# New order tables for five instruction streams of a Mamba block with a mixture of experts

### Which function is being tuned?

```python
# x: [16, 256, 128] float32; D_MODEL 128, D_INNER 256, D_STATE 16, 4 taps, 8 experts, FFN 512
def _mamba(x, ...):
    xi, z = jnp.split(x @ in_proj_w.T, 2, axis=-1)
    xc = silu(causal_depthwise_conv(xi, conv_w) + conv_b)
    dt, Bmat, Cmat = jnp.split(xc @ x_proj_w.T, [DT_RANK, DT_RANK + D_STATE], axis=-1)
    dt = softplus(dt @ dt_proj_w.T + dt_proj_b)
    dA = jnp.exp(dt[..., None] * -jnp.exp(A_log))
    dBx = dt[..., None] * Bmat[:, :, None, :] * xc[..., None]
    h = dA_t * h + dBx_t              # scan over the sequence, for each of 16 states
    y = einsum('bdn,bn->bd', h, C_t)  # the read-out
    return ((y + D * xc) * silu(z)) @ out_proj_w.T

x1 = x + _mamba(_layernorm(x, ln1_g, ln1_b), ...)
h = _layernorm(x1, ln2_g, ln2_b)
a = x1 + relu(h @ ffn_w1.T + ffn_b1) @ ffn_w2.T + ffn_b2
x = _layernorm(x + a)
acc = 0
for wg, wu, wd in experts:            # all 8 experts, dense
    acc = acc + (silu(x @ wg) * (x @ wu)) @ wd
return _layernorm(x + acc)
```

### Which lines change?

The five tables get new numbers, so that side operations are issued at other points of each engine's stream and of the load queue's. The set of instructions, the tiles, the semaphores, the skeleton and the `wake` matmuls are the same.

```diff
--- before.py
+++ after.py
@@ -26,48 +26,48 @@
 
 
 
-PE_AT = {"c 2": -39.2, "conv 1": -38.55, "c 3": -38.2, "z 1": -37.85, "x_proj 1": -36.85, "c 4": -35.85,
-         "dt_proj 1": -35.2, "c 5": -31.55, "c 6": -28.55, "c 7": -28.2, "c 8": -24.55, "c 9": -7.85, "c 10": -6.267,
-         "c 11": -6.133, "c 12": 4.15, "c 13": 5.8, "c 14": 8.8, "c 15": 10.8, "sum_chain": 11.68, "sum 12": 11.76,
-         "sum 13": 11.84, "sum 14": 11.92, "sum 15": 12.45, "out_proj": 12.8, "turn_h": 14.15, "ffn1 0": 14.4,
-         "ffn1 1": 14.5, "ffn1 2": 14.657, "ffn1 3": 14.714, "ffn2 0": 14.771, "ffn2 1": 14.829, "ffn2 2": 14.886,
-         "ffn2 3": 14.943, "turn_x": 15.8, "turn_y": 28.8}
-DVE_AT = {"split_bc 1": -36.55, "dt_x 1": -34.2, "scan 0": -8.2, "read 0": -7.85, "scan 1": -7.55, "scan 2": -6.85,
-          "read 1": -6.6, "scan 3": -6.5, "read 2": -6.2, "read 3": -5.55, "scan 4": -4.2, "read 4": -0.267,
-          "scan 5": -0.133, "scan 6": 0.733, "read 5": 0.867, "scan 7": 1.15, "scan 8": 2.45, "read 6": 3.7,
-          "scan 9": 3.8, "read 7": 3.9, "read 8": 4.45, "read 9": 4.8, "scan 10": 5.8, "scan 11": 6.45,
-          "scan 12": 7.15, "scan 13": 7.45, "read 10": 7.8, "read 11": 8.45, "scan 14": 8.8, "read 12": 9.1,
-          "read 13": 9.2, "read 14": 10.15, "scan 15": 10.45, "read 15": 11.1, "gate 0": 11.2, "gate 1": 11.8,
-          "norm2": 12.1, "norm2_end": 12.2, "norm3": 13.45, "norm3_end": 14.15, "split_x": 14.45, "norm4": 28.45,
-          "norm4_end": 30.45}
-ACT_AT = {"split_hi 0": -37.9, "copy_in 1": -37.8, "split_hi 1": -36.85, "aside 2": -24.85, "aside 3": -24.3,
-          "split_hi 3": -24.2, "aside 4": -24.1, "aside 5": -23.9, "scale_x": -23.8, "aside 6": -23.55,
-          "aside 7": -23.267, "aside 8": -23.133, "aside 9": -22.94, "bring 2": -22.88, "aside 10": -22.82,
-          "aside 11": -22.76, "split_hi 2": -21.55, "bring 3": -18.85, "bring 4": -17.55, "aside 12": -15.2,
-          "aside 13": -14.9, "aside 14": -14.8, "aside 15": -14.55, "bring 5": -8.55, "split_hi 4": -1.2,
-          "bring 6": 0.45, "bring 7": 0.8, "bring 8": 1.15, "bring 9": 2.15, "bring 10": 4.15, "bring 11": 5.8,
-          "split_hi 5": 6.7, "split_hi 6": 6.8, "bring 12": 6.9, "bring 13": 7.45, "bring 14": 9.15,
-          "split_hi 7": 10.1, "bring 15": 10.2, "split_down 0": 10.8, "split_down 1": 11.4, "split_down 2": 11.5,
-          "turned_h": 13.36, "split_down 3": 13.42, "relu 0": 13.48, "relu 1": 13.54, "relu 2": 14.45,
-          "relu 3": 14.8, "split_down 4": 15.15, "high_x": 15.8, "split_down 5": 16.8, "take_sum": 17.45,
-          "split_down 6": 22.8, "split_down 7": 26.8}
-POOL_AT = {"w 1": -56.85, "w 2": -55.55, "w 3": -52.267, "w 4": -52.133, "w 5": -51.32, "w 6": -51.24,
-           "add_bias": -51.16, "w 7": -51.08, "w 8": -49.6, "split_lo 0": -49.5, "w 9": -48.85, "w 10": -32.85,
-           "w 11": -32.32, "split_lo 1": -32.24, "w 12": -32.16, "w 13": -32.08, "w 14": -29.2, "w 15": -21.85,
-           "w 16": -20.55, "w 17": -19.85, "w 18": -19.55, "split_lo 2": -17.85, "w 19": -13.2, "w 20": -11.3,
-           "rsqrt 1 0": -11.2, "w 21": -11.1, "add 0": -9.2, "split_lo 3": -7.85, "add 1": -6.55, "w 22": -6.267,
-           "rsqrt 2 0": -6.133, "w 23": -5.3, "w 24": -5.2, "add 2": -5.1, "split_lo 4": -4.55, "w 25": -4.32,
-           "w 26": -4.24, "add 3": -4.16, "add 4": -4.08, "w 27": -2.55, "add 5": -0.2, "add 6": 3.8, "w 28": 4.1,
-           "add 7": 4.2, "w 29": 4.45, "add 8": 5.733, "split_lo 5": 5.867, "w 30": 6.15, "add 9": 6.45,
-           "add 10": 7.45, "add 11": 7.8, "w 31": 8.15, "split_lo 6": 10.45, "split_down 0": 12.45,
-           "split_down 1": 12.733, "split_lo 7": 12.867, "split_down 2": 13.4, "rsqrt 1 1": 13.5,
-           "split_down 3": 14.8, "residuals": 17.45, "rsqrt 2 1": 20.15, "split_down 4": 30.15,
-           "split_down 5": 31.15, "split_down 6": 31.8, "split_down 7": 37.8}
-SP_AT = {"down 0": 0.8, "store_bc 0": 1.45, "down 1": 2.4, "b 2": 2.5, "b 3": 2.733, "b 4": 2.867, "b 5": 4.15,
-         "down 2": 4.45, "tail_weights": 5.4, "b 6": 5.5, "down 3": 6.45, "b 7": 7.733, "store_bc 1": 7.867,
-         "expert 3": 8.8, "b 8": 9.8, "expert 4": 10.733, "b 9": 10.867, "down 4": 11.15, "b 10": 11.45,
-         "b 11": 12.733, "expert 5": 12.867, "b 12": 51.075, "expert 6": 51.15, "b 13": 51.225, "b 14": 52.15,
-         "down 5": 56.15, "down 6": 58.8, "expert 7": 78.733, "b 15": 78.867, "down 7": 79.45}
+PE_AT = {"c 2": -39.2, "conv 1": -38.85, "c 3": -38.2, "z 1": -36.2, "x_proj 1": -35.55, "c 4": -33.2,
+         "dt_proj 1": -32.85, "c 5": -32.55, "c 6": -31.55, "c 7": -27.55, "c 8": -24.2, "c 9": -7.85,
+         "c 10": -6.267, "c 11": -6.133, "c 12": 4.8, "c 13": 6.15, "c 14": 7.8, "c 15": 9.8, "sum_chain": 11.68,
+         "sum 12": 11.76, "sum 13": 11.84, "sum 14": 11.92, "sum 15": 12.15, "out_proj": 12.45, "turn_h": 13.8,
+         "ffn1 0": 14.1, "ffn1 1": 14.2, "ffn1 2": 14.4, "ffn1 3": 14.5, "ffn2 0": 14.68, "ffn2 1": 14.76,
+         "ffn2 2": 14.84, "ffn2 3": 14.92, "turn_x": 15.8, "turn_y": 19.8}
+DVE_AT = {"split_bc 1": -36.55, "dt_x 1": -34.55, "scan 0": -8.85, "scan 1": -7.85, "read 0": -6.55,
+          "scan 2": -6.267, "read 1": -6.133, "read 2": -5.85, "scan 3": -5.267, "read 3": -5.133, "scan 4": -4.2,
+          "scan 5": -1.85, "read 4": -0.2, "read 5": 0.4, "scan 6": 0.5, "read 6": 1.733, "scan 7": 1.867,
+          "scan 8": 2.15, "scan 9": 3.15, "read 7": 3.8, "read 8": 4.8, "scan 10": 5.15, "read 9": 5.733,
+          "scan 11": 5.867, "read 10": 6.15, "read 11": 6.45, "scan 12": 7.15, "read 12": 7.45, "scan 13": 8.15,
+          "read 13": 8.45, "scan 14": 9.4, "read 14": 9.5, "scan 15": 9.8, "read 15": 10.45, "gate 0": 10.733,
+          "gate 1": 10.867, "norm2": 11.8, "norm2_end": 12.45, "norm3": 13.8, "norm3_end": 14.15, "split_x": 14.8,
+          "norm4": 19.8, "norm4_end": 26.45}
+ACT_AT = {"copy_in 1": -37.9, "split_hi 0": -37.8, "split_hi 1": -36.55, "split_hi 3": -25.9, "aside 2": -25.8,
+          "aside 3": -25.55, "aside 4": -24.85, "aside 5": -24.6, "aside 6": -24.5, "aside 7": -23.55,
+          "aside 8": -22.94, "aside 9": -22.88, "aside 10": -22.82, "bring 2": -22.76, "aside 11": -22.267,
+          "aside 12": -22.133, "split_hi 2": -21.9, "scale_x": -21.8, "aside 13": -18.2, "bring 3": -16.55,
+          "bring 4": -15.55, "bring 5": -14.6, "aside 14": -14.5, "aside 15": -14.2, "split_hi 4": -0.55,
+          "bring 6": 0.1, "bring 7": 0.2, "split_hi 5": 1.1, "split_hi 6": 1.2, "bring 8": 2.733, "bring 9": 2.867,
+          "bring 10": 3.8, "bring 11": 4.8, "bring 12": 6.8, "bring 13": 7.15, "bring 14": 8.15, "split_hi 7": 9.1,
+          "bring 15": 9.2, "split_down 0": 10.1, "split_down 1": 10.2, "split_down 2": 10.45, "turned_h": 12.45,
+          "relu 0": 13.15, "relu 1": 13.375, "relu 2": 13.45, "split_down 3": 13.525, "relu 3": 14.8,
+          "split_down 4": 15.45, "high_x": 15.8, "split_down 5": 16.45, "take_sum": 17.15, "split_down 6": 17.45,
+          "split_down 7": 20.45}
+POOL_AT = {"w 1": -77.85, "w 2": -72.2, "w 3": -59.2, "w 4": -50.85, "w 5": -50.2, "w 6": -43.85,
+           "split_lo 0": -43.2, "w 7": -42.55, "w 8": -40.85, "w 9": -40.55, "w 10": -39.85, "split_lo 1": -36.85,
+           "w 11": -30.94, "split_lo 2": -30.88, "w 12": -30.82, "w 13": -30.76, "w 14": -30.2, "add_bias": -29.85,
+           "w 15": -28.85, "w 16": -25.267, "w 17": -25.133, "w 18": -24.267, "w 19": -24.133, "split_lo 3": -18.55,
+           "rsqrt 1 0": -17.2, "w 20": -16.85, "w 21": -16.2, "add 0": -14.85, "w 22": -14.2, "w 23": -13.55,
+           "add 1": -12.85, "rsqrt 2 0": -6.2, "add 2": -5.55, "add 3": -2.85, "w 24": -2.55, "split_lo 4": -2.32,
+           "add 4": -2.24, "split_lo 5": -2.16, "w 25": -2.08, "w 26": -0.64, "w 27": -0.58, "add 5": -0.52,
+           "w 28": -0.46, "w 29": 0.45, "add 6": 1.8, "split_lo 6": 2.45, "add 7": 3.15, "add 8": 5.45, "w 30": 7.4,
+           "add 9": 7.5, "add 10": 8.8, "add 11": 9.8, "w 31": 10.733, "split_down 0": 10.867, "split_down 1": 11.45,
+           "split_down 2": 11.8, "split_lo 7": 13.1, "residuals": 13.2, "rsqrt 1 1": 13.45, "split_down 3": 16.15,
+           "rsqrt 2 1": 20.15, "split_down 4": 25.45, "split_down 5": 28.45, "split_down 6": 43.8,
+           "split_down 7": 64.8}
+SP_AT = {"store_bc 0": 1.4, "b 2": 1.5, "b 3": 2.45, "b 4": 4.15, "b 5": 5.8, "b 6": 6.68, "tail_weights": 6.76,
+         "b 7": 6.84, "down 0": 6.92, "store_bc 1": 7.68, "expert 3": 7.76, "b 8": 7.84, "down 1": 7.92, "b 9": 8.15,
+         "down 2": 8.45, "down 3": 10.4, "b 10": 10.5, "b 11": 12.15, "expert 4": 13.45, "down 4": 15.8,
+         "b 12": 21.375, "b 13": 21.45, "expert 5": 21.525, "down 5": 96.075, "expert 6": 96.15, "expert 7": 96.225,
+         "down 6": 97.4, "b 14": 97.5, "b 15": 97.8, "down 7": 98.8}
 
 
 def placed(table, start, end):
```

### What did one profiled run look like?

One profiled execution on the slowest core, in us unless ns is written; L12 is line 12 of the kernel. 1 busy time (PEld: TensorE's weight loads), 2 busy tenths in 40 slices (PEclk: granted clock), 3 DMA queues, 4 the chain that ended last, 5 costly groups with the idle time before them and its releaser, 6 DMA issues.

```text
span 149.7 us, 2794 instructions; the slowest of 8 cores (148.8 to 149.7 us)
## 1 busy us (share of the span) xinstructions
PE 140.2 (94%) x938; PEld 119.1 (80%) x938; DVE 108.5 (72%) x196; ACT 100.7 (67%) x195; POOL 92.5 (62%) x83
## 2 busy tenths in 40 slices
PE   7997869889989999999999999999999999999990
PEld 5575737454555989999999995899999999999990
DVE  0566799999997995798988985460665566557643
ACT  4867999999999999983566490137456447564520
POOL 4110379999999998999999999935133003030102
PEclk9999999999999999999999999999999999999999
DMA  5793478953793512955400000000000000000011
GB/s 75 226 291 121 73 210 83 282 178 127 186 221 103 156 59 95 180 150 163 117 0 2 7 0 0 0 0 4 0 0 0 4 0 0 0 4 0 0 37 35
DMA packets 11522, 11.94 MB, mean 80 GB/s; under 512 B 1229, under 2 KB 7413, under 8 KB 11509
## 3 DMA queue, kind: packets, MB, share of 16 engines
q1 hardware_dynamic: 11221, 11.69, 30.2%
q10 hardware_dynamic: 288, 0.09, 0.3%
HBM read 11.45 MB, written 0.33 MB: 79 GB/s over the span
## 4 chain that ended last, share of the span: by engine, by line
PE 72%; DVE 8%; ACT 7%; issue 7%; DMA 2%; POOL 1%; POOLq 0%; DVEq 0%; ACTq 0%
PE ps_f L523 8%; PE ps_d L480 7%; PE ps_d L484 7%; PE ps_d L481 7%; ACT ps_d L702 4%; PE ps_f L353 4%; PE ps_c L484 4%; PE ps_c L481 3%; PE ps_c L480 3%; PE ps_f L521 3%; PE ps_f L519 3%; PE ps_f L520 3%; PE ps_y L430 3%; PE ps_y L443 2%; DMA xf<-x 2%
## 5 line engine op out<-in xcount | busy, mean ns | idle before, releaser
L1150 POOL TENSOR_TENSOR slots<-u,b_rep 128x512 f32<-128x512 f32 x31 | 39.0, 1277 | 10.2 <-DVE b_rep L950 9.0
L957 DVE TENSOR_TENSOR_SCAN slots<-ps_d,slots 128x512 f32<-128x512 f32 (+1 forms) x33 | 38.2, 1178 | 0.9 <-ACT ps_d L702 0.4
L1181 POOL TENSOR_TENSOR wd_lo<-w_down,wd_hi 128x512 fp32r<-128x512 f32 x8 | 10.8, 1350 | 23.8 <-ACT wd_hi L750 23.8
L480 PE MATMUL ps_d<-x_hi,w_lo 128*128 128x256 f32 x84 | 24.8, 296 | 0.0
L756 ACT ACTIVATE sg<-ps_d 128x512 f32<-128x512 f32 x21 | 12.5, 595 | 18.3 <-PE ps_d L484 18.3
L484 PE MATMUL ps_d<-x_lo,w_hi 128*128 128x256 f32 x84 | 23.4, 279 | 0.0
L481 PE MATMUL ps_d<-x_hi,w_hi 128*128 128x256 f32 x84 | 23.4, 278 | 0.0
L1017 DVE TENSOR_TENSOR hm<-sg,ps_d 128x512 f32<-128x512 f32 x21 | 14.3, 679 | 8.8 <-PE ps_d L484 7.2
L1175 POOL TENSOR_TENSOR w_lo<-w_stage,w_hi 128x1024 fp32r<-128x1024 f32 x8 | 19.0, 2373 | 0.0
L430 PE MATMUL ps_y<-slots,ident 128*128 128x512 f32 x30 | 15.2, 605 | 1.8 <-DVE slots L966 1.8
L480 PEld LDWEIGHTS ps_d<-x_hi,w_lo 128*128 128x128 f32 x84 | 15.8, 188 | 0.4 <-issue 0.3
(11 more groups left out here) (186 smaller groups left out, 333.6 us busy)
## 6 DMA issues: line engine op xcount, KB each, us to landing
b_rep<-bc_dram SPq DMA_DIRECT2D x14, 256.0 KB, 5.8
w_stage<-wg SPq DMA_DIRECT2D x8, 256.0 KB, 3.4
w_stage<-wu SPq DMA_DIRECT2D x8, 256.0 KB, 4.4
w_down<-wd SPq DMA_DIRECT2D x8, 256.0 KB, 6.6
w_sb<-w SPq DMA_DIRECT2D x2, 256.0 KB, 7.0
xf<-x SPq DMA_DIRECT2D x2, 128.0 KB, 4.1
win_sb<-win SPq DMA_DIRECT2D x1, 256.0 KB, 5.0
wout_sb<-wout SPq DMA_DIRECT2D x1, 128.0 KB, 5.8
```

The source lines that it names most:

```text
L480: mm(dst[:, tile(i)], w_lo[:, e, part, f], x_hi[:, c, :], start=True, stop=False)
L957: nc.vector.tensor_tensor_scan(slot(g)[:, at], decay(g)[:, at], slot(g)[:, at], 0.0, ALU.mult, ALU.add).then_inc(scanned, 1)
L1150: tt(both(slot(g)), both(u[:, c, :]), twice(b_rep[:, q % B_RING, tile(g % 2)]), ALU.mult).then_inc(w_ready, 1)
```

### What were the times without the change?

| | |
|---|---|
| time, median of 2 runs | 151.78 us (151.62 to 151.95) |
| profiled execution, its own time | 151.51 us |
| its span on the slowest core | 149.7 us (148.8 to 149.7 over the cores) |
| PE busy | 140.2 us (94%) |
| DVE busy | 108.5 us (72%) |
| ACT busy | 100.7 us (67%) |
| POOL busy | 92.5 us (62%) |
| chain that ended last | PE 72%, DVE 8%, ACT 7%, issue 7%, DMA 2%, POOL 1% |

### What happened to the run time?

New time over old: 1.005, so close to no change.

| | before | after |
|---|---|---|
| time, median | 151.78 us | 152.56 us (151.51 to 153.70) |
| ratio to the kernel before | | 1.005, 95% interval 1.003 to 1.007 |
| profiled execution, its own time | 151.51 us | 152.59 us |
| its span, slowest core | 149.7 us | 150.4 us (149.1 to 150.4 over the cores) |

The kernel became slower by 0.5%.

The account below looks back on a forecast made before the run. TensorE was taken to bound the kernel from about 63 us, and ahead of that a chain through chunk 0's second and third layer norms; 151.8 + 1.1 + 0.3 = 153.2 us, range 151.1 to 155.0.

Parts of the forecast that it names:

- the main term: Ahead of the experts, GpSimd's net extra work before its first root of chunk 0 starts the experts 1.1 us later.
- the sum: Whole kernel: 151.8 us before, plus 1.1 us at the experts' start, plus 0.3 us later on GpSimd, gives 153.2 us.
- TensorE bounds the kernel from 63 us on: Stretch from 63 to 80 us: TensorE is busy for all 17.00 us, and no order can shorten its work.
- nothing gives a delay back: TensorE in the experts: its fillers do not shrink, so the experts' later start, 1.1 us, stays in the time.
- The low split of expert 3 ahead of GpSimd's first root: GpSimd before its first root, chunk 0: four splits instead of three, one product fewer; 2.36 more, 1.26 less, 1.1 us net.
- the one more product: GpSimd up to its second root: one more product, 1.26 us, claimed to fit behind the delay of the first root.
- the first root's start: GpSimd, chunk 0: the root followed straight upon a product at 51.45 us; after the change estimated between 52.3 and 53 us.
- the way to the other side: Load queue: earlier B loads keep GpSimd ahead, first scans close TensorE's 1.3 us of idle time; kernel takes 150.8 us.
- The scaling by D: ScalarE, 0.90 us between two SiLUs: x_proj of chunk 1 and its scans about 0.6 us later, mostly hidden in GpSimd's delay.
- GpSimd's later products and splits in the experts' stretch: GpSimd's last product of chunk 1 and the low split of expert 7 stand later in its stream; 0.3 us allowed.

### Why was the prediction right in time and only partly right in its cause?

The forecast was 153.2 us (151.1 to 155.0), slower but within 2%; 152.56 us were measured, ratio 1.005 (1.003 to 1.007). That is a loss of 0.8 us instead of the forecast 1.4 us. It lies in the range partly by luck: the main term, 1.1 us at the start of the experts, came out as 0.28 us on the mean core, and a part of what was lost instead is a wider spread over the cores (standard deviation of their spans 0.56 us, before 0.40), which the sum did not have.

The main cause of the measured loss: the new orders give GpSimd one product more to do ahead of its second reciprocal root in the chain that leads to the experts (the one of the third layer norm of chunk 0), and the new load queue, which should pay for it, brings a few B loads too late. With all engines in their new orders, the load queue decides the time. With the old load queue the kernel took 152.92 us, ratio 1.0082 (1.0059 to 1.0105). With the new queue the ratio is 1.005. With the loads of three down weights moved behind the B loads 9 to 11, and B loads 14 and 15 moved ahead of expert 7's weights, it took 151.74 us, ratio 0.9986 (0.9966 to 1.0006): the whole loss is gone.

GpSimd's time up to that second root shows the bookkeeping. Mean of the eight cores, in us: work and idle time run from GpSimd's first product of chunk 0 to the second root, the last two columns are counted from the first softplus of chunk 0. `x_hi` is ScalarE's high part of the experts' input, with which the experts of a chunk start.

| kernel | work | idle | second root | `x_hi` of chunk 0 |
|---|---|---|---|---|
| before | 41.00 | 1.75 | 45.52 | 47.70 |
| changed kernel | 42.20 | 0.91 | 45.88 | 47.98 |
| new engine orders, old load queue | 42.17 | 1.67 | 46.60 | 48.68 |
| changed, three down weights later, B loads 14 and 15 earlier | 42.18 | 0.62 | 45.57 | 47.72 |
| changed, the low split of expert 3 and the scaling by D put back | 42.23 | 1.87 | 46.86 | 48.94 |

With the new engine orders there are 1.2 us more work in this stretch; what the kernels differ in is the idle time.

In the experts' stretch the changed kernel shows one more wait. B load 14, which could have been issued at about 55 us, stood behind weights whose buffer came free at 66.75 us, was issued at 68.15 us and was waited for at 76.00 us, for 0.66 us; TensorE then waited 0.56 us for GpSimd's chain of sums. Only one core of eight showed this in the profiled execution, and it was the slowest, by 0.14 us. With the down weights alone moved the ratio was 1.0035 (1.0013 to 1.0057), so by the times most of the loss came back with B loads 14 and 15; the profiled execution of that kernel, its fastest, has no such wait, so no trace shows this share.

Point by point:

- **TensorE bounds the kernel from 63 us on, and nothing gives a delay back.** Right. It is busy for 17.00 of 17.00 us between 63 and 80 us before and after, and from `x_hi` of chunk 1 to the end every kernel takes 40.7 to 40.9 us on every core. But that holds only while GpSimd's chain of sums just keeps up: after the change it did not on one core.
- **The low split of expert 3 ahead of GpSimd's first root delays the experts by 1.1 us.** This step failed in two ways. First, the sum put the gain of the new load queue at nothing. With the queue held at the old one, the first root came 1.27 us later than before (38.54 against 37.27 us after the first softplus), the experts 0.98 us later, and the kernel lost 0.8%, 1.2 us, near the forecast term. With the new queue the root came 0.53 us later and the experts 0.28 us. Second, the split was the wrong entry to blame: it only moves from behind the first root to ahead of it, where it fills a wait. With it put back behind the root (and the scaling by D put back too) the first root came 1.3 us earlier, but GpSimd was then idle for 0.52 to 1.43 us ahead of it, the second root came 0.98 us later than in the changed kernel, and the time was 153.47 us, slower by 0.6%. The term that counts at the second root is the one more product, 1.26 us, which the prediction let fit behind the same shift: 1.20 us more work less 0.84 us less idle time gives the 0.36 us by which the second root came later.
- **It took the first root's start for fixed before.** It was not: over the eight cores of the kernel before it lies between 36.45 and 37.86 us after the softplus, as GpSimd waited up to 1.6 us for B loads in all. The new queue issues the first B loads ahead of down weights and cut the mean of that wait from 1.0 to 0.5 us; the idle time ahead of the second root, 0.29 us on the mean core, went too. Both paid for a part of the extra product. The prediction named the earlier B loads, but only as the way to the other side.
- **The scaling by D costs 0.6 us on ScalarE, mostly hidden.** Right in kind, 0.41 us in size: 15.12 to 15.53 us from the softplus to the SiLU of z, on all cores alike.
- **0.3 us for GpSimd's later products and splits in the experts' stretch.** The size was near (0.16 us on the mean core, 0.79 us on the slowest: 47.72 against 46.93 us), the cause was another. With the old engine orders of that stretch the ratio was 1.0029 (1.0007 to 1.0052), not clearly below that of the whole change, and with the new orders and the B loads early the loss was zero. The new orders of the stretch use up GpSimd's slack: VectorE's last scan waits for its product by 2.25 to 3.14 us on every core, where it waited 0.42 to 0.52 us. The late load then makes TensorE wait.
- **The load queue as a source of loss was left out.** This is the missing term; the prediction saw in it only a gain. The Trainium skill, page "DMA: Bandwidth & Descriptors", section "Queues, rings and completion order", says that on each DMA engine descriptors are consumed in ring order, and its section "Anatomy of one DMA — SWDGE (gpsimd) path" that the issuing sequencer is the one that waits on semaphores, not the DMA engines. The runs agree with the second in effect: one weight load held back by a semaphore held back the B loads behind it by 13 us (55 to 68 us), and with those ahead of it GpSimd had no wait for them. What order the packets took inside the DMA engines no run here shows.

Left open: how the loss divides between the B loads of 36 to 47 us and loads 14 and 15, which were not moved alone. The four comparisons (new queue, and new engine orders only ahead of the experts, 1.0029, the whole change 1.005, down weights moved 1.0035, loads 14 and 15 moved as well 0.9986) overlap in their intervals except for the last step. It was not tried either what the old engine orders would do with the best queue. They may gain from it: on the four cores that waited 0.74 us or less for the first B loads, the kernel before reached `x_hi` of chunk 0 47.50 us after the softplus, and no core with the new orders ahead of the experts came below 47.69 us. So the new orders may still cost about 0.2 us that the queue hides; that is an estimate from these two numbers.

### What carries over to other kernels?

A queue that issues in program order is an engine like the others: for each load ask not only when it is needed, but which semaphore of the loads ahead of it opens last. Loads with an early need and an early right to go (here 256 KB of B rows) belong ahead of loads that wait for a buffer. Where a time is the slowest of eight cores, read every core: a wait of 0.66 us on one of them is a loss that the mean core hides. Where the work of an engine up to a wait grows, count the idle time that it can fill up to each of the waits, not up to the first alone: an operation moved ahead of a wait may be free if it fills idle time that would otherwise stand between two such waits.

### What was not expected?

The tables of the load queue and of the engines are worth something only together: the new queue with the old engine orders ahead of the experts and the new ones behind took 154.62 us (1.0177), the old queue with the new engine orders 152.92 us (1.0082), while the two matched sets, old with old and new with new, differ by 0.5%. And when a core gets its x does not decide how long it then takes: before the change, the two cores with the earliest softplus (13.42 and 13.44 us) and the two with the latest (14.49 and 14.59 us) all reached `x_hi` 47.5 us later. It goes with the wait for the first B loads: these four waited at most 0.74 us, the other four 1.29 to 1.60 us, and they took 47.7 to 48.0 us.
